# Recurrent layer with gated feed-forward: the opening's statistics, loads and first attention in another order

### What does this kernel compute?

```python
xn = layernorm(x)                      # no gain, eps 1e-5
S[t] = a*S[t-1] + (1-a)*xn[t]          # a = sigmoid(decay_logit), per feature
s = S @ W.T + b + depthwise_conv5(xn) + conv_b
gf = global_net(xn.mean(over all 4096 rows))       # 1024-512-256-1
out = xn
for _ in range(3):
    tf = coupling_net(out)             # 1024-1024-512-256-1, gelu, sigmoid
    coupling = 0.1 + 2*r*(0.7*gf + 0.3*tf - 0.5)
    out = out + coupling * twist(out)
y = x + s * silu(out)
```

### What was edited?

The x_n ring has seven buffers in place of five. Tiles 0 and 1 of x_t are loaded by a plain DMA, and VectorE adds the spread mean (before, the mean was written over the tile by one DMA and x added by a second, adding one). The first group's statistics are written and read back on ScalarE's DMA queue, not GpSimd's and SyncE's. Four z_sums, not six, stand ahead of tile 0's first layers. The retention weights are loaded after all x_n loads, into four ring buffers, and scaled in period 0 between cycles 1 and 2. Tile 0's attention and its evictions stand in period 0, behind the first layers of tile 1. `mrT` holds all groups, and `rm` shares `sd`'s memory.

```diff
--- before.py
+++ after.py
@@ -73,8 +73,6 @@
     place(("l2", 0, 0, 1), 3)
     place(("l3", 0, 0), 4)
     place(("l4", 0, 0), 5)
-    for d in range(4):
-        place(("a", 0, d), d)
     place("gz", 4)
     place("g1", 5)
     place("g2", 6)
@@ -93,6 +91,11 @@
             for j in range(4):
                 place(("u", k + 1, j), 2 * j)
                 place(("v", k + 1, j), 2 * j + 1)
+        if k == 0:
+            place(("a", 0, 0), 4)
+            place(("a", 0, 1), 5)
+            place(("a", 0, 2), 6)
+            place(("a", 0, 3), 7)
         place(("l2", k, 2, 0), 0)
         place(("l2", k, 2, 1), 1)
         if k + 1 < NT:
@@ -142,8 +145,8 @@
         stat = sb("stat", [P, NGRP, 32], F32)
         sd = sb("sd", [P, NB], F32)
         mv = sb("mv", [P, 2, 8], F32)
-        mrT = [sb(f"mrT{i}", [P, 32], F32) for i in range(2)]
-        rm = sb("rm", [P, NB], F32)
+        mrT = sb("mrT", [P, NGRP, 32], F32)
+        rm = sd
         rmsum = sb("rmsum", [P, 1], F32)
         MR = [sb(f"MR{i}", [P, 2, TT], F32) for i in range(2)]
         xn = [sb(f"xn{i}", [P, NCH * TT], F32) for i in range(3)]
@@ -168,7 +171,8 @@
         pb = [e_(nc.psum_tensor(f"pb{i}", [P, 512], F32)) for i in range(8)]
 
         gw1b = pre[:].rearrange("p a b t -> p (a b t)").bitcast(BF16).rearrange("p (c m) -> p c m", c=NCH)
-        ring = [xr[0], xr[1], Zb, Gb, xn[2]]
+        ring = [xn[2], sv_[0], Gb, Zb, xr[0], xr[1], sv_[1]]
+        NR = len(ring)
         z_row = scanb[0:1].rearrange("p c t -> p (c t)")
 
         def ct(t):
@@ -184,12 +188,14 @@
         s_w3 = sem("s_w3")
         s_g1 = sem("s_g1")
         s_g2 = sem("s_g2")
-        s_wst = [sem(f"s_wst{i}") for i in range(2)]
-        s_rl = [sem(f"s_rl{i}") for i in range(5)]
+        s_wst = [sem(f"s_wst{i}") for i in range(4)]
+        s_rl = [sem(f"s_rl{i}") for i in range(7)]
         s_x = [sem(f"s_x{i}") for i in range(3)]
-        s_mr = sem("s_mr")
+        s_xf = [sem(f"s_xf{i}") for i in range(2)]
+        s_mr = [sem(f"s_mr{i}") for i in range(2)]
         s_nm = [sem(f"s_nm{i}") for i in range(3)]
         s_xa = [sem(f"s_xa{i}") for i in range(2)]
+        s_scr0 = sem("s_scr0")
         s_scr = sem("s_scr")
         s_out = [sem(f"s_out{i}") for i in range(2)]
 
@@ -213,6 +219,7 @@
         s_gd = sem("s_gd")
         s_ga = sem("s_ga")
 
+        s_xm = sem("s_xm")
         s_xn = sem("s_xn")
         s_cast = sem("s_cast")
         s_halo = sem("s_halo")
@@ -262,51 +269,45 @@
             sync.dma_start(out=srb[:], in_=sr_h.broadcast_to([P, 4])).then_inc(s_small, 16)
 
             def ring_load(i):
-                if i >= 5:
-                    sync.wait_ge(s_z, i - 4)
-                sync.dma_start(out=bl(ring[i % 5]),
-                               in_=xr_h[2 * i:2 * i + 2].rearrange("b p f -> p b f")).then_inc(s_rl[i % 5], 16)
+                if i >= NR:
+                    sync.wait_ge(s_z, i - NR + 1)
+                sync.dma_start(out=bl(ring[i % NR]),
+                               in_=xr_h[2 * i:2 * i + 2].rearrange("b p f -> p b f")).then_inc(s_rl[i % NR], 16)
+
+            def first_x(k):
+                sync.dma_start(out=xn[k][:], in_=xt[k]).then_inc(s_xf[k], 16)
 
             def mean_spread(k):
 
-                sync.wait_ge(s_mr, 16 * (k + 1))
+                sync.wait_ge(s_mr[k % 2], 16 * (k // 2 + 1))
                 sync.dma_start(out=ct(xn[k % 3]),
                                in_=MR[k % 2][:, 0, :].unsqueeze(1).broadcast_to([P, NCH, TT])
                                ).then_inc(s_nm[k % 3], 16)
 
             def w_load(i):
-                if i >= 2:
-                    sync.wait_ge(s_wc, i - 1)
+
+                sync.wait_ge(s_z, i + 10)
                 sync.dma_start(
-                    out=bl(sv_[i % 2]),
-                    in_=wts_h[2 * P * i:2 * P * (i + 1)].rearrange("(c p) m -> p c m", p=P)).then_inc(s_wst[i % 2], 16)
+                    out=bl(ring[i + 2]),
+                    in_=wts_h[2 * P * i:2 * P * (i + 1)].rearrange("(c p) m -> p c m", p=P)).then_inc(s_wst[i], 16)
 
             def mr_load(k):
-                if k >= 2:
-                    sync.wait_ge(s_xn, k - 1)
-                sync.wait_ge(s_scr, 64 if k < 2 else 64 * NGRP)
+                sync.wait_ge(s_xn, k - 1)
+                sync.wait_ge(s_scr, 64 * (NGRP - 1))
                 sync.dma_start(out=MR[k % 2][:].rearrange("p s t -> p (s t)"),
-                               in_=scr[k * 512:(k + 1) * 512].partition_broadcast(P)).then_inc(s_mr, 16)
+                               in_=scr[k * 512:(k + 1) * 512].partition_broadcast(P)).then_inc(s_mr[k % 2], 16)
 
             ring_load(0)
+            first_x(0)
             ring_load(1)
             ring_load(2)
             ring_load(3)
-            w_load(0)
             ring_load(4)
-            w_load(1)
-            mr_load(0)
-            mean_spread(0)
-            ring_load(5)
-            mr_load(1)
-            mean_spread(1)
-            ring_load(6)
-            ring_load(7)
-            w_load(2)
-            ring_load(8)
-            w_load(3)
-            for i in range(9, NT):
+            first_x(1)
+            for i in range(5, NT):
                 ring_load(i)
+            for i in range(4):
+                w_load(i)
             for k in range(NT + 1):
                 if k + 2 < NT:
                     mr_load(k + 2)
@@ -353,24 +354,19 @@
             pool.memset(xnb[0][:, :, 0:2], 0.0)
             def add_x(k):
 
-                pool.wait_ge(s_nm[k % 3], 16 * (k // 3 + 1))
+                pool.wait_ge(s_nm[k % 3], 16 * ((k - 2) // 3 + 1))
                 pool.dma_start(out=xn[k % 3][:], in_=xt[k], accum_op=ALU.add).then_inc(s_x[k % 3], 16)
 
             def add_residual(k):
                 pool.wait_ge(s_fin, k + 1)
                 pool.dma_start(out=xr[k % 2][:], in_=xt[k], accum_op=ALU.add).then_inc(s_xa[k % 2], 16)
 
-            for g in range(NGRP):
+            for g in range(1, NGRP):
                 pool.wait_ge(s_mrT, g + 1)
-                if g >= 1:
-                    pool.wait_ge(s_scr, 64 * g)
                 for i in range(4):
                     dst = scr[g * 1024:(g + 1) * 1024].rearrange("(j i q) -> i j q", i=4, q=32)
-                    pool.dma_start(out=dst[i], in_=mrT[g % 2][32 * i:32 * i + 8, :]).then_inc(s_scr, 16)
-                if g == 0:
-                    add_x(0)
-                    add_x(1)
-                if g == 2:
+                    pool.dma_start(out=dst[i], in_=mrT[32 * i:32 * i + 8, g, :]).then_inc(s_scr, 16)
+                if g == 3:
                     halo(0)
             for k in range(NT):
                 if k + 2 < NT:
@@ -461,28 +457,30 @@
                 act.activation(out=Gb[:], in_=Zb[:], func=AF.Silu).then_inc(s_tg, 1)
 
             root(0)
+            act.wait_ge(s_mrT, 1)
+            for i in range(4):
+                dst = scr[0:1024].rearrange("(j i q) -> i j q", i=4, q=32)
+                act.dma_start(out=dst[i], in_=mrT[32 * i:32 * i + 8, 0, :]).then_inc(s_scr0, 16)
             root(1)
-            root(2)
+            act.wait_ge(s_scr0, 64)
+            for k in range(2):
+                act.dma_start(out=MR[k][:].rearrange("p s t -> p (s t)"),
+                              in_=scr[k * 512:(k + 1) * 512].partition_broadcast(P)).then_inc(s_mr[k], 16)
             cast_x(0)
-            root(3)
             act.wait_ge(s_set, 1)
             for j in range(4):
                 gelu_u(0, j)
                 keep_uv(0, j)
-            cast_x(1)
-            root(4)
             gelu2(0, 0, 0)
             gelu2(0, 0, 1)
             gelu3(0, 0)
             tanh_k(0, 0)
+            root(2)
+            cast_x(1)
+            root(3)
             cast_scan(0)
-            root(5)
-            evict(0, 0)
-            evict(0, 1)
-            root(6)
-            evict(0, 2)
-            evict(0, 3)
-            root(7)
+            for g in range(4, NGRP):
+                root(g)
             bank = filled("g1")
             for m in range(4):
                 a = act.activation(out=gch1b[:, m:m + 1], in_=bank[:, m:m + 1], func=AF.Gelu,
@@ -524,6 +522,9 @@
                     gelu_pre(k, 2, j)
                     if k + 1 < NT:
                         keep_uv(k + 1, j)
+                if k == 0:
+                    for d in range(4):
+                        evict(0, d)
                 if k + 1 < NT:
                     cast_scan(k + 1)
                 gelu2(k, 2, 0)
@@ -556,11 +557,11 @@
             dve.wait_ge(s_set, 1)
             def stats(g):
                 for s in (2 * g, 2 * g + 1):
-                    dve.wait_ge(s_rl[s % 5], 16 * (s // 5 + 1))
+                    dve.wait_ge(s_rl[s % NR], 16 * (s // NR + 1))
                     for b in range(2):
                         for h in range(2):
                             i = dve.bn_stats(out=bnst[:, 2 * (s % 2) + b, h, :],
```

(69 more changed lines are left out.)

### Where does the old version spend its time?

How to read it: one execution, slowest core, us unless ns; L and a number is a source line. 1 busy time by engine, 2 the same in 40 slices (tenths; PEclk the granted TensorE clock), 3 DMA queues, 4 the chain that set the end, 5 groups by cost and what they waited for, 6 DMA issues and landing times.

```text
span 865.6 us, 16562 instructions; the slowest of 8 cores (855.9 to 865.6 us)
## 1 busy us (share of the span) xinstructions
PE 714.5 (83%) x5916; PEld 570.3 (66%) x5916; DVE 582.5 (67%) x908; ACT 543.0 (63%) x1078; POOL 90.2 (10%) x145
## 2 busy tenths in 40 slices
PE   0303489949999999999999999999999999999730
PEld 0000154327888888888888888888888888888620
DVE  3303456235687878687787878787878786876862
ACT  1000054025787869697978878787878696979631
POOL 6001110200001011010101010101010110100000
PEclk9956799968999999999999999999999999999965
DMA  8989465140044444445354444454444444431233
GB/s 195 254 127 266 126 216 179 57 114 1 1 98 111 98 111 100 110 98 149 70 148 84 131 94 136 104 128 109 101 111 98 111 99 111 98 98 32 68 97 97
DMA packets 36863, 98.13 MB, mean 113 GB/s; under 512 B 2992, under 2 KB 22448, under 8 KB 30640
## 3 DMA queue, kind: packets, MB, share of 16 engines
q0 software_dynamic: 9808, 38.31, 24.6%
q1 hardware_dynamic: 26976, 58.77, 20.5%
HBM read 68.20 MB, written 16.81 MB: 98 GB/s over the span
## 4 chain that ended last, share of the span: by engine, by line
PE 71%; DMA 11%; ACT 6%; DVE 5%; issue 4%; SPq 0%; ACTq 0%; POOL 0%; DVEq 0%; POOLq 0%
PE pb L817 20%; PE pb L847 13%; PE pb L793 10%; PE pb L805 10%; PE pb L850 8%; PE pb L827 5%; PE pb L782 4%; DMA Gb<-x_n 4%; DMA scr_stats<-mrT 3%; DMA xn<-x_n 2%; DVE bnst L562 1%; PE pb L835 1%; DMA Zb<-x_n 1%; ACT h L426 1%; DMA xr<-x_n 1%
## 5 line engine op out<-in xcount | busy, mean ns | idle before, releaser
L817 PE MATMUL pb<-h,w2b 128*128 128x256 bf16 x1536 | 181.3, 277 | 18.2 <-ACT h L426 16.5
L817 PEld LDWEIGHTS pb<-h,w2b 128*128 128x128 bf16 x1536 | 150.5, 99 | 44.6 <-issue 25.6
L426 ACT ACTIVATE h<-pre,svec_s 128x256 bf16<-128x256 f32 x256 | 116.1, 522 | 48.8 <-DVE pre L647 45.2
L847 PE MATMUL pb<-svb,wtsb 128*128 128x256 bf16 x1024 | 132.7, 273 | 1.8 <-issue 1.1
L793 PE MATMUL pb<-xnb,w1b 128*128 128x256 bf16 x1024 | 123.0, 271 | 0.0
L847 PEld LDWEIGHTS pb<-svb,wtsb 128*128 128x128 bf16 x1024 | 98.9, 98 | 17.5 <-issue 6.1
L793 PEld LDWEIGHTS pb<-xnb,w1b 128*128 128x128 bf16 x1024 | 98.8, 97 | 14.7 <-issue 1.0
L629 DVE TENSOR_SCALAR tk<-tk,c1col,c0col 128x256 f32<-128x256 f32 x48 | 19.7, 411 | 126.4 <-ACT tk L444 126.2
L433 ACT ACTIVATE h<-pb,svec_s 128x256 bf16<-128x256 f32 x192 | 78.5, 470 | 37.0 <-PE pb L817 35.2
L850 PE MATMUL pb<-xnb,diag 128*128 128x256 bf16 x640 | 91.0, 272 | 0.0
L805 PE MATMUL pb<-xnb,w1b 128*128 128x256 bf16 x512 | 87.2, 271 | 0.0
(11 more groups left out here) (102 smaller groups left out, 964.3 us busy)
## 6 DMA issues: line engine op xcount, KB each, us to landing
xn<-MR SPq DMA_DIRECT2D x16, 1024.0 KB, 5.0
xn<-x_t POOLq DMA_DIRECT2D x16, 1024.0 KB, 9.2
xr<-x_t POOLq DMA_DIRECT2D x16, 1024.0 KB, 8.8
y_t<-xr SPq DMA_DIRECT2D x16, 1024.0 KB, 4.3
xr<-x_n SPq DMA_DIRECT2D x7, 1024.0 KB, 9.7
sret<-w_ret_t SPq DMA_DIRECT2D x4, 1024.0 KB, 22.2
MR<-scr_stats SPq DMA_DIRECT2D x16, 256.0 KB, 5.1
Zb<-x_n SPq DMA_DIRECT2D x3, 1024.0 KB, 12.1
```

The source lines that it names most:

```text
L426: act.activation(out=h1[0][:, 2 * j + m, :], in_=pre[:, n % 4, m, :], func=AF.Gelu, bias=svec[:, SV_B1 + 2 * j + m:SV_B1 + 2 * j + m + 1]) ...
L817: i = pe.matmul(out=bank[:, m * TT:(m + 1) * TT], lhsT=w2b[:, cc, e * P:(e + 1) * P], rhs=h1[c == 0][:, cc, :], start=(cc == 0), stop=(cc ...
L847: pe.matmul(out=o, lhsT=wtsb[:, c, e * P:(e + 1) * P], rhs=svb[:, c, :], start=(c == 0), stop=False)
```

### What were the times without the change?

| | |
|---|---|
| time, median of 3 runs | 865.32 us (864.52 to 866.58) |
| span of the profiled execution, slowest core | 865.6 us (cores: 855.9 to 865.6) |
| mean granted TensorE clock | 0.936 to 0.942 of full |
| TensorE matmul busy | 714.5 us (83%) |
| VectorE, ScalarE, GpSimd busy | 582.5, 543.0, 90.2 us |
| bytes moved by DMA in the first 200 us | 33.21 MB |
| chain that ended last, whole span | TensorE 71%, DMA 11%, ScalarE 6%, VectorE 5%, issue 4% |

### Did it help?

Run time went down by 4.1%.

The changed kernel takes 831.09 us, the kernel before in the same measurement 865.95 us: ratio 0.9587, 95% interval 0.9562 to 0.9612, or 34.9 us less. (A few executions were longer at a lower granted clock on some cores; these two times are medians with them, the ratios and the times of the experiments are without them.) Prediction: 814 us, range 800 to 834.

The account below looks back on a forecast made before the run. The prediction took the opening to be bound by how fast all 16 x_n loads pass through the ring, afterwards by bytes at 238 GB/s. Sum: 865.3 - 62 + 10.5 = 814 us, 8 in 10 between 800 and 834.

Parts of the forecast that it names:

- The first statistics waited in a busy queue: Opening: the first statistics' write took 23.20 us, and tile 0 and the next ring loads waited behind it in the same queues.
- Tile 0 reaches TensorE near 48 us: Opening: with the first statistics' write off the busy queue, tile 0 should reach TensorE near 48 us.
- From then on the opening is bound by bytes, 238 GB/s: Opening: 24.1 MB at 238 GB/s take 101 us; cycle 1 starts near 127 us, 62 us earlier.
- eight z_sums of 1.74 us: End of the opening: one z_sum priced at 13.91 / 8 = 1.74 us, two of them behind the last load.
- the predicted 127: End of the opening: cycle 1 of tile 0 starts near 127 us, 62 us earlier than before.
- the predicted 108: Opening: the last load lands near 108 us, after 101 us of bytes from 3 us on and some 4 us of gaps.
- Tile 0's attention comes back as 10.5 us: Period 0, already filled by TensorE: the moved attention, eight times 1.42 us or 11.4 us, adds 10.5 us to the sum.
- the 1 us expected to fall into idle time: Period 0: of the attention's 11.4 us, about 1 us falls into idle time of TensorE.
- TensorE reached its last z_sums late: Opening of the kernel before: TensorE reached the last eight z_sums late, at 163.63 us, behind tile 0's attention.
- The weight loads: End of the opening: the four weight loads land near 125 us, in time; their scaling fits VectorE's wait for cycle 2.
- eleven early loads: Opening: eleven x_n loads need no work of tile 0.
- The way to the other side: ScalarE's queue: small writes wait as long, holding back roots, casts and weights; 876 us; slower by over 0.2%: 0.03.

### Why was the prediction right in its direction and range, and 17 us too low?

**Main cause.** The changed kernel is 34.9 us faster because tile 0's first layers start on TensorE at 56.0 us and not at 106.8, which takes idle time of TensorE (92.3 us down to 47.9 ahead of cycle 1) out of the opening. Of the 50.8 us, 28.7 are tile 0's input being ready earlier (55.9 us for 84.6), and the other 22 are TensorE starting at once when it is ready. For the first, two parts of the change are both needed, since each took one transfer of tile 0's way out from behind loads still under way. With only the 4 KB write of the first statistics put back on GpSimd's queue, the changed kernel took 865.2 us, with the layers at 92.7 us. With only the two-step load of tiles 0 and 1 put back it took 856.6 us, layers at 83.2. For the second it is the new order of the statistics and the z_sums. In the kernel before, the layers stood behind six z_sums, and the inverse deviations of the last two were taken only behind the next group's statistics, which waited for the eighth x_n load; the last two z_sums began at 98.5 us. The traces show this, but no run put that order back alone, so what it is worth in time is not measured. Moving the first statistics to ScalarE's queue in the kernel before, with nothing else, gave 862.7 us against 868.0: the write fell from 23.2 to 7.1 us, but the spread and the adding load of x came behind it (tile 0 ready at 83.7 us), and the two last z_sums ahead of the layers held them until 100.8. In the changed kernel and in the two variants with a part put back, cycle 1 follows the start of the layers by 83.0, 80.7 and 81.1 us, and in the kernel before by 82.0: the start of the layers sets the rest.

**"The first statistics waited in a busy queue": right.** With the write back on GpSimd's queue its data could be read at 81.7 us, and the last casting weight load on that queue landed at 80.8 us. The Trainium skill, "DMA: Bandwidth & Descriptors", section "Queues, rings and completion order", has each DMA engine turn round-robin between queue rows while one ring is taken in order. The traces agree: in the kernel before, the same four writes took 23.2 us on GpSimd's queue and 7.1 on ScalarE's, and put back on GpSimd's queue in the changed kernel some 51 us, while the DMA engines were full each time. GpSimd's queue is not slow by itself: of its 32 writes of this kind in the first 200 us of the kernel before, the median took 1.7 us to land.

**"Tile 0 reaches TensorE near 48 us": 8 us too early.** It was 56.0. The way back of the statistics took 10.14 us among the other loads, and ScalarE issued it, at 38.9 us, only after its square root for the second group, whose x_n load landed near 35.3 us.

**"From then on the opening is bound by bytes, 238 GB/s": wrong, the step that failed.** The prediction had the last x_n load land near 108 us with only the last statistics and two z_sums behind it, and for the price of a z_sum it read the chain's row of 13.91 us on TensorE, marked x32, as eight z_sums of 1.74 us. It was four, of 3.48 us: a z_sum leaves 8 records. So 16 of them cost some 56 us of TensorE, not 28, a sum that the prediction never set beside the bytes' time, and after tile 0's layers twelve stood in one unbroken piece of 43.9 us. DMA meanwhile fell to 114 GB/s from 75 to 100 us: the ring was full, and no x_n load was issued between 49.2 and 90.1 us, when the next z_sum freed a buffer. With half of each z_sum left out, so that it cost what the prediction had assumed, cycle 1 started at 125.2 us against the predicted 127 (the prediction's terms add up to 126), and the kernel took 817.7 us. Cycle 1 was thus 13.8 us earlier than in the changed kernel, with tile 0's layers no earlier, so the price of the z_sums alone is enough for the 12 us of the miss in the opening. It is also the run in which the loads do come last: its last x_n load landed at 105.9 us, against the predicted 108.

The Trainium skill, "FP8 and Floating Point Precision", section "TensorE Precision Notes", has true fp32 take four passes through the array. The trace agrees: z_sums in a row start 3.44 us apart, so the fp32 matmul with 512 columns took 3.44 / 4 = 0.86 us, and the bf16 one with 256 columns 1.76 / 16 = 0.11 us, so 3.9 times as much for each column.

**"Tile 0's attention comes back as 10.5 us": right, slightly small.** Period 0 grew by 11.44 us, the attention's own 11.4; the 1 us expected to fall into idle time did not. Some 1.7 us came in later; their cause is open, and the cores of one execution differ by 3.9 us. The prediction also counted it as a loss that TensorE reached its last z_sums late, behind the attention; that was wrong. Moving the attention alone in the kernel before cost 1.8%: 13.2 us from cycle 1 on, and nothing won ahead of it, since there the attention had filled waits for loads. In the changed kernel, where the opening's end is unbroken TensorE work, it should by estimate cost about as much in either place (11.4 us); that comparison was not run.

**The weight loads: right.** Moved to the end, the last was issued at 117.6 us and landed some 7 us later, as predicted (125), and they delayed nothing visible: from cycle 1 to tile 2's layers only the attention's time was added. The ring's length, which the prediction counted on for eleven early loads, did not matter: with five buffers the kernel took 831.9 us.

**The way to the other side** (the small writes wait as long on ScalarE's queue) did not come: 7.1 us where it was measured.

Sum: -62 predicted and -49.75 measured for the opening, +10.5 and +11.44 for period 0, and 1.7 elsewhere: 814 becomes 829, the profiled span; the time of 831.09 us is 2 us above it. All these misses go the same way, so no error hid another, and the time lies 3 us inside the upper end of the range.

### What carries over to other kernels?

Divide a row's time by what one call of the helper leaves in the profile, and check it against another row, before you call a stage bound by bytes: add up each engine's work in the stage and compare it with the bytes' time. A transfer of 4 KB on the critical way must not share a queue with bulk loads, and when one such wait is taken away, follow the same data on to its next queue, and look at what else the waiting engine must do first; here the first fix alone won 0.6%. Where an engine runs in program order, a small result (here the inverse deviations) should not stand behind a later wait for a load. Work that sits on the critical engine may still be free if it fills that engine's waits: moving it out of them cost 1.8% here.

### What did the runs show of the hardware beyond what was expected?

- Loads on one queue slow the bulk loads on another. With the ring of seven and the plain tile loads, the last casting weight load on GpSimd's queue landed 75.5 us after its issue, against 53.5 us before, with the DMA engines full in both. The casting loads are the same in both. So the same small write waited 23.2 us on that queue before, but some 51 us in the changed kernel with the write put back.
- After idle time the granted clock was for a while at the lower of its two levels (1.2 and 2.4 GHz): in the kernel with the attention moved alone, TensorE had waited 5.4 us for a load and its statistics, and the four z_sums behind took 15.62 us against 13.91 in the kernel before. The first of them took 5.3 us at a mean granted clock of 0.66, the other three 3.6 each at 1.00. Over 150 to 175 us the mean was 0.78 against 1.00 before, where TensorE had no such wait.
